# Right operands copied into PSUM from DMA'd rows instead of made by picking matmuls, and one more pair of products split by VectorE

### Which function is being tuned?

```python
e = stack([tbl_f[ids[:, f]] for f in range(48)], axis=1)      # 512 x 48 x 32
x0 = transpose(e, (0, 2, 1)); xk = x0                          # 512 x 32 x 48
for i, (W, b) in enumerate(((W0, b0), (W1, b1))):
    cross = einsum('bkf,bkg->bkfg', x0, xk).reshape(B, K, F * fv)
    z = relu(einsum('bkc,cd->bkd', cross, W) + b)              # d = 128
    if i != 1: xk, direct = split(z, 2, axis=2)                # 64 and 64
    else: direct = z
    results.append(direct)
h = concatenate([concatenate(results, axis=2).sum(axis=1), dense_ctx], axis=1)
h = maximum(h @ W_top1 + b_top1, 0); h = maximum(h @ W_top2 + b_top2, 0)
y = h @ W_top3                                                 # 512 x 1
```

### What does the change do?

The right operands of x and y no longer come from matmuls. ScalarE applies relu once to all 128 rows of the layer 0 output, the first 64 rows go to DRAM (y_dram), and SyncE's queue brings every right operand, with its rows repeated, from DRAM into a new SBUF tensor right_sb. ScalarE copies each one into its PSUM bank (take_right). The halves xs and ys, their two VectorE subtractions (low_x, low_y) and the 0/1 matrices are gone. KIND has eight P, five D and four N, where it had eight, four and five, in another order. The transposes write their columns with a stride of kt, so that both relus write in the order in which they read. The wait for left operands is cut into three semaphores, and the memory of the partial sums is smaller.

```diff
-KIND = "PNPDPNPDPNDPNPDNP"
+KIND = "PDPNPDPNDPNDPPDNP"
...
-PE_RIGHT = {0: (13, 1), 1: (14, 1), 2: (0, 0), 3: (0, 0), 4: (1, 0), 5: (4, 0), 6: (7, 0), 7: (10, 0)}
+ACT_RIGHT = {0: (10, 1), 1: (12, 1), 2: (16, 1), 3: (0, 0), 4: (2, 0), 5: (4, 0), 6: (6, 0), 7: (8, 0)}
...
-START_RIGHT = {0: (0, 3), 1: (0, 5), 2: (0, 5), 3: (0, 5), 4: (1, 4), 5: (1, 6), 6: (1, 9), 7: (1, 11)}
+START_RIGHT = {0: (0, 2), 1: (0, 4), 2: (0, 5), 3: (0, 5), 4: (1, 4), 5: (1, 4), 6: (1, 8), 7: (1, 8)}
...
+        def put_right_x(queue, t, g):
+            queue.dma_start(right_sb[:, g, :],
+                            x_dram[t % LEFTS, RIGHT[g][1], 0:V, :].unsqueeze(1).broadcast_to([V, U, COLS])) \
+                .then_inc(landed[g], 16)
...
+        def put_right_y(queue, t, g):
+            b = RIGHT[g][1]
+            queue.dma_start(right_sb[:, g, :],
+                            y_dram[t % 2, V * b:V * (b + 1), :].unsqueeze(1).broadcast_to([V, U, COLS])) \
+                .then_inc(landed[g], 16)
...
-            for t in range(TILES):
+            for s in range(-2, TILES):
+                if s >= 0:
+                    sp.wait_ge(y_ready, s + 1)
...
+                    sp.dma_start(y_dram[s % 2], y[0:HID, s % 2, :]).then_inc(y_saved, 16)
+                    sp.wait_ge(y_saved, 16 * (s + 1))
+                    for g in range(NGX, NG):
+                        if s:
+                            sp.wait_ge(right_in[g], s)
+                        put_right_y(sp, s, g)
+                t = s + 2
...
+                    for g in (0, 1, 3):
+                        sp.wait_ge(right_in[g], t)
+                        put_right_x(sp, t, g)
+                    for a in range(NA):
+                        put_left(sp, t, a)
+                for b in range(NBX):
+                    put_left_mix(sp, t, b)
...
-                    last = nc.tensor.transpose(right[0:F, ROWS_BANK, k * ns:(k + 1) * ns],
+                    last = nc.tensor.transpose(right[0:F, ROWS_BANK, k::kt],
...
-                nc.tensor.matmul(right[:, bank, :], pick[:, PICK_OF[RIGHT[g][1]], :], src, start=True, stop=True) \
-                    .then_inc(right_in[g], 1)
...
-            def low_x(t):
-                dve.wait_ge(x_hi, t + 1)
-                nc.vector.tensor_tensor(xs[HID:HID + F, t % 2, :], right[0:F, ROWS_BANK, :],
-                                        xs[0:F, t % 2, :].bitcast(F32), ALU.subtract).then_inc(x_lo, 1)
-
-            def low_y(t):
-                dve.wait_ge(y_hi, t + 1)
-                dve.wait_ge(y_full, t + 1)
-                nc.vector.tensor_tensor(ys[HID:P, t % 2, :], acc0[0:HID, :], ys[0:HID, t % 2, :].bitcast(F32),
-                                        ALU.subtract).then_inc(y_lo, 1)
...
-                nc.scalar.copy(xs[0:F, t % 2, :], right[0:F, ROWS_BANK, :]).then_inc(x_hi, 1)
+
+            def take_right(s, g):
+
+                bank = BANK[g]
+                of = s if g < NGX else s - 1
+                act.wait_ge(landed[g], 16 * (of + 1) * (NBX if RIGHT[g][1] == "mix" else 1))
...
+                nc.scalar.copy(right[:, bank, :], right_sb[:, g, :]).then_inc(right_in[g], 1)
...
-                nc.scalar.activation(ys[0:HID, t % 2, :], acc0[0:HID, :], ACT.Relu, bias=bias0[0:HID]) \
-                    .then_inc(y_hi, 1)
-                if t >= 2:
                     act.wait_ge(summed0, t // 2)
-                kt = tile_place(t)[2]
-                nc.scalar.activation(y[HID:P, t % 2, :].rearrange("p (b k) -> p k b", k=kt),
-                                     acc0[HID:P, :].rearrange("p (k b) -> p k b", k=kt), ACT.Relu,
-                                     bias=bias0[HID:P]).then_inc(y_direct, 1)
-                act.wait_ge(y_hi, t + 1)
-                nc.scalar.activation(acc0[0:HID, :], acc0[0:HID, :], ACT.Relu, bias=bias0[0:HID]).then_inc(y_full, 1)
+                    act.wait_ge(y_saved, 16 * (t - 1))
+                nc.scalar.activation(y[:, t % 2, :], acc0[:], ACT.Relu, bias=bias0[:]).then_inc(y_ready, 1)
```

More of the change, by code:

```diff
@@ L70 @@
 ACT_RELU1 = 3
-DVE_LOW_X = 16
-DVE_LOW_Y = 13
 DVE_SUM0 = 6
 DVE_SUM1 = 9
-START_RIGHT = {0: (0, 3), 1: (0, 5), 2: (0, 5), 3: (0, 5), 4: (1, 4), 5: (1, 6), 6: (1, 9), 7: (1, 11)}
+START_RIGHT = {0: (0, 2), 1: (0, 4), 2: (0, 5), 3: (0, 5), 4: (1, 4), 5: (1, 4), 6: (1, 8), 7: (1, 8)}
 START_ROWS_2 = (1, 5)
 START_X_2 = (1, 6)
-START_LOW_X_2 = (1, 8)
 START_RELU0 = (1, 2)
-START_LOW_Y = (1, 4)
 def right_place(t, g):
-    at, ahead = PE_RIGHT[g]
+    at, ahead = ACT_RIGHT[g]
     return START_RIGHT[g] if t == 1 else (t - ahead, at)
@@ L96, in x_place @@
     return START_X_2 if t == 2 else (t - 2, ACT_X)
-def low_x_place(t):
-    return START_LOW_X_2 if t == 2 else (t - 2, DVE_LOW_X)
 def relu0_place(t):
     return START_RELU0 if t == 0 else (t, ACT_RELU0)
[L107 to L111, removed]
 def tile_place(t):
@@ L178 @@
 PARTS_TO_FINISH = sum(1 for m, _ in PART_LIST if PARTS[m] < 4)
+PARTIAL = min(m for m in range(NBLK) if PARTS[m] < 4) * TPB // 2
+PARTIAL_SAMPLES = P // 2
 def build(nc, ids, bases, dense, table, w0_plain, w0_split, w1_plain, w1_split, b0, b1, wt1, bt1, wt2, bt2, wt3,
-          pick_c, factors_c, out):
+          factors_c, out):
     with ExitStack() as ctx:
@@ L201, in build @@
         ident = sb("ident", [P, P], F32)
-        pick = sb("pick", [P, NPICK, P], F32R)
-        xs = sb("xs", [P, 2, COLS], F32R)
         x_full = sb("x_full", [F, COLS], F32)
         left = sb("left", [P, LEFTS * SLOTS, COLS], F32)
+        right_sb = sb("right_sb", [P, NG, COLS], F32)
         y = sb("y", [P, 2, COLS], F32)
-        ys = sb("ys", [P, 2, COLS], F32R)
         z = sb("z", [P, 2, COLS], F32)
@@ L214, in build @@
         w_lo = sb("w_lo", [P, N0S + N1S, C], F32R)
-        sums0 = sb("sums0", [P, TILES // 2, P], F32)
-        sums1 = sb("sums1", [P, TILES // 2, P], F32)
+        sums0 = sb("sums0", [P, TILES // 2 - PARTIAL, PARTIAL_SAMPLES], F32)
+        sums1 = sb("sums1", [P, TILES // 2 - PARTIAL, PARTIAL_SAMPLES], F32)
         bias0 = sb("bias0", [P, 1], F32)
@@ L231, in build @@
         y_out = z[0:1, 0, :]
-        pick_f = sums1[:, 0:NPICK, :]
         flat = prod[:].rearrange("p r e c -> p (r e c)")
@@ L252, in build @@
         left_two = sem("left_two")
-        left_in = sem("left_in")
+        left_four = sem("left_four")
+        left_mix = sem("left_mix")
+        x_wrapped = sem("x_wrapped")
+        landed = [sem(f"landed{g}") for g in range(NG)]
         w0_in = sem("w0_in")
@@ L256, in build @@
         factors_in = sem("factors_in")
-        pick_in = sem("pick_in")
         small_in = sem("small_in")
@@ L260, in build @@
         consts = sem("consts")
-        picks = sem("picks")
         padded = sem("padded")
@@ L271, in build @@
         transposed = sem("transposed")
-        x_hi = sem("x_hi")
-        x_lo = sem("x_lo")
         right_in = [sem(f"right_in{g}") for g in range(NG)]
@@ L279, in build @@
         contracted = sem("contracted")
[L280 to L283, removed]
+        y_ready = sem("y_ready")
+        y_saved = sem("y_saved")
         z_ready = sem("z_ready")
@@ L292, in build @@
         block = ctx.enter_context(nc.Block())
-        x_dram = nc.dram_tensor("x_dram", (LEFTS, F, COLS), F32, kind="Internal").ap()
-        LEFT_DMAS = NA - 2 + NBX
+        x_dram = nc.dram_tensor("x_dram", (LEFTS, NBX, V + SHIFTS - 1, COLS), F32, kind="Internal").ap()
+        y_dram = nc.dram_tensor("y_dram", (2, HID, COLS), F32, kind="Internal").ap()
         def put_rows(queue, n, which):
@@ L305, in put_left, with put_left_mix, put_right_mix @@
         def put_left(queue, t, a):
[L306 to L315, removed]
+            b, half = divmod(a, V // U)
+            queue.dma_start(left[:, t % LEFTS * SLOTS + 1 + a, :],
+                            x_dram[t % LEFTS, b, U * half:U * (half + 1), :].unsqueeze(0).broadcast_to([V, U, COLS])) \
+                .then_inc(left_two if a < 2 else left_four, 16)
+        def put_left_mix(queue, t, b):
+            n = U * SHIFTS
+            queue.dma_start(left[n * b:n * (b + 1), t % LEFTS * SLOTS + MIX, :],
+                            x_dram[t % LEFTS, b, U:V, :].unsqueeze(1).broadcast_to([U, SHIFTS, COLS])) \
+                .then_inc(left_mix, 16)
+        def put_right_x(queue, t, g):
+            queue.dma_start(right_sb[:, g, :],
+                            x_dram[t % LEFTS, RIGHT[g][1], 0:V, :].unsqueeze(1).broadcast_to([V, U, COLS])) \
+                .then_inc(landed[g], 16)
+        def put_right_mix(queue, t, b):
+            n, src = U * SHIFTS, x_dram[t % LEFTS, b, U:V, :]
+            queue.dma_start(right_sb[n * b:n * (b + 1), RIGHT.index(("x", "mix")), :],
+                            bass.AP(src.tensor, src.offset, [[COLS, U], [COLS, SHIFTS], [1, COLS]])) \
+                .then_inc(landed[RIGHT.index(("x", "mix"))], 16)
+        def put_right_y(queue, t, g):
[3 more added lines that the diff above has]
+                .then_inc(landed[g], 16)
         @block.sync
```

(136 more changed lines are left out.)

### What did one profiled run look like?

One profiled execution on the slowest core, in us unless ns is written; L12 is line 12 of the kernel. 1 busy time (PEld: TensorE's weight loads), 2 busy tenths in 40 slices (PEclk: granted clock), 3 DMA queues, 4 the chain that ended last, 5 costly groups with the idle time before them and its releaser, 6 DMA issues.

```text
span 969.6 us, 10631 instructions
## 1 busy us (share of the span) xinstructions
PE 919.7 (95%) x3624; PEld 633.0 (65%) x3624; DVE 872.8 (90%) x788; ACT 543.9 (56%) x586; POOL 800.6 (83%) x455
## 2 busy tenths in 40 slices
PE   0469999999999999999999999999999999999988
PEld 0346667766766766776766766666667766667654
DVE  4349999999999999999999999999999999999980
ACT  1236655655655656565666665656666656565642
POOL 7668999999999999999889998898899866766741
PEclk9989999999999999999999999999999999999999
DMA  4616213343321333333123433333233423213000
GB/s 151 152 35 162 66 40 83 84 92 84 91 63 47 72 83 92 84 85 90 47 54 80 99 84 84 82 71 63 59 78 84 98 80 79 65 43 86 1 0 7
DMA packets 68518, 72.73 MB, mean 75 GB/s; under 512 B 34209, under 2 KB 37537, under 8 KB 68210
## 3 DMA queue, kind: packets, MB, share of 16 engines
q1 hardware_dynamic: 61042, 67.94, 28.0%
q0 software_dynamic: 6144, 3.16, 2.1%
q10 hardware_dynamic: 1280, 0.97, 0.4%
HBM read 65.74 MB, written 3.15 MB: 71 GB/s over the span
## 4 chain that ended last, share of the span: by engine, by line
PE 91%; DMA 2%; DVE 2%; POOL 2%; issue 1%; SPq 1%; ACT 1%; POOLq 0%; ACTq 0%; DVEq 0%
PE acc L478 27%; PE acc L489 18%; PE acc L500 18%; PE acc L490 17%; PE right L458 6%; PE right L433 3%; POOL grouped L382 1%; DVE prod L662 1%; DMA x_dram<-x_full 1%; PE right L542 1%; SPq L307 1%; DMA left<-x_dram 1%; PE pprod L550 0%; PE acc L550 0%; DVE prod_lo L667 0%
## 5 line engine op out<-in xcount | busy, mean ns | idle before, releaser
L390 POOL TENSOR_TENSOR prod_lo<-prod,prod_hi 128x1024 fp32r<-128x1024 f32 x256 | 612.4, 2400 | 111.9 <-ACT prod_hi L722 107.7
L662 DVE TENSOR_TENSOR prod<-right,left 128x1024 f32<-128x1024 f32 x416 | 490.9, 1218 | 35.2 <-PE right L458 20.4
L722 ACT CAST prod_hi<-prod 128x1024 fp32r<-128x1024 f32 x256 | 266.9, 1055 | 163.3 <-DVE prod L662 163.0
L489 PE MATMUL acc<-prod_hi,w_hi 128*128 128x512 f32 x768 | 303.5, 395 | 13.4 <-issue 7.3
L478 PE MATMUL acc<-prod,w_full 128*128 128x512 f32 x640 | 303.3, 596 | 3.4 <-DVE prod L662 2.3
L500 PE MATMUL acc<-prod_lo,w_hi 128*128 128x512 f32 x768 | 302.0, 474 | 0.0
L490 PE MATMUL acc<-prod_hi,w_lo 128*128 128x512 f32 x768 | 301.5, 393 | 0.0
L382 POOL DMA_INDIRECT grouped<-in_tables,idx x192 | 187.1, 974 | 35.5 <-issue 26.0
L500 PEld LDWEIGHTS acc<-prod_lo,w_hi 128*128 128x128 f32 x768 | 144.9, 189 | 93.9 <-issue 75.1
L478 PEld LDWEIGHTS acc<-prod,w_full 128*128 128x128 f32 x640 | 121.2, 190 | 95.0 <-issue 78.1
L489 PEld LDWEIGHTS acc<-prod_hi,w_hi 128*128 128x128 f32 x768 | 144.8, 189 | 50.4 <-issue 12.7
(11 more groups left out here) (48 smaller groups left out, 259.8 us busy)
## 6 DMA issues: line engine op xcount, KB each, us to landing
left<-x_dram SPq DMA_DIRECT2D x189, 256.0 KB, 3.6
left<-x_dram SPq DMA_DIRECT2D x95, 80.0 KB
grouped<-in_tables,idx POOLq DMA_INDIRECT x192, 2.4
x_dram<-x_full SPq DMA_DIRECT2D x32, 96.0 KB, 1.9
prod<-in_w_split SPq DMA_DIRECT2D x2, 1024.0 KB, 5.5
rows<-grouped SPq DMA_DIRECT2D x8, 192.0 KB, 4.2
rows<-grouped SPq DMA_DIRECT2D x30, 48.0 KB, 3.4
left<-x_dram ACTq DMA_DIRECT2D x3, 256.0 KB, 4.4
```

What stands on the lines that cost most here:

```text
L390: nc.gpsimd.tensor_tensor(prod_lo[:, n % SPLIT_RING], prod[:, RING_NO[s, j] % RING], prod_hi[:, n % SPLIT_RING].bitcast(F32), ALU.subtract) \
L489: nc.tensor.matmul(acc, w_hi[:, 2 * w + e, :], hi, start=(j in (0, NP0) and e == 0), stop=False)
L662: nc.vector.tensor_tensor(prod[:, n % RING], r, two, ALU.mult).then_inc(multiplied, 1)
L722: nc.scalar.copy(prod_hi[:, n % SPLIT_RING], src).then_inc(hi_ready, 1)
```

### How fast was the old version?

| | before |
|---|---|
| median of 3 runs | 971.33 us |
| profiled execution | 971.45 us, span 969.6 us |
| PE busy | 919.7 us (95%) |
| DVE busy | 872.8 us (90%) |
| POOL busy | 800.6 us (83%) |
| ACT busy | 543.9 us (56%) |
| moved by DMA | 72.73 MB, mean 75 GB/s |

### Did it help?

The kernel now needs 5.3% more time.

The kernel after takes 1024.0 us (median of 4 runs, 1020.12 to 1025.5) against 971.64 us before in the same rounds: ratio 1.0531, 95% interval 1.0495 to 1.0566. It is 5.3% slower. 957 us had been forecast.

A forecast was written before the change was run, and what follows sets the result against it. VectorE was to become the bound at 26.75 us a tile, plus 0.5 allowed for ScalarE: 27.25, so 0.45 x 32 = 14 us less, start zero. 971.3 - 14 = 957 us, 8 times in 10 between 944 and 974.

The forecast's parts named there:

- TensorE no longer the bound: TensorE per tile: from 27.7 us to 25.5 us, with the picking matmuls deleted and one native pair turned split.
- the same prices: TensorE time per tile: 1.75 us for each native pair, 1.35 us for each split pair, 0.9 us for transposes.
- VectorE the new bound: VectorE per tile: 26.9 us less 1.37 for x and y low halves, plus 1.22 for a fifth: 26.75 us.
- 0.5 us a tile allowed for ScalarE's order: Allowance for in-order copies awaiting DMA or a late relu, holding up VectorE's high half; makes a tile 27.25 us.
- ScalarE's work, estimated at 21 us a tile: ScalarE from 16.9 us: eight copies and one high half more, less x and y halves; not a bound.
- 0.45: Forecast gain in us per tile, from 27.7 to 27.25 us; times 32 tiles gives 14 us.
- The start counted as zero: Kernel start: shorter wait for left operands in the second multiply against y operands' DRAM trip, counted as 0 us.
- the 14 us: Total forecast gain over the kernel: 0.45 us a tile x 32 tiles.
- the sum: Whole kernel: 971.3 us before, less 14 us from the tiles and zero for the start, gives 957 us.
- The way to the other side: Copies behind DMAs in ScalarE's queue stall VectorE 1.5 us a tile: 28.2 us, kernel about 987; slower given 0.14.

### Why was the prediction wrong?

**The main cause, and the step that failed.** The kernel became 52 us slower because the change also moved the DMA copies rows<-grouped, which bring each tile's gathered rows to TensorE's transposes. The prediction has no term for them: it took it that what feeds a tile's transposes stays on time, and gave no reason. In the kernel before, SyncE ran ahead through its list without a wait for the output of layer 0 (y): the copies for tile 4 were issued at 102.38 us, some 10 us before ScalarE copied out the transposed rows (x_full, 112.58 us). The new list has the copies for tile s + 2 in the turn of tile s, behind the wait for relu's y of that tile, its store to DRAM, the landing of the store and four loads of 256 KB. At tile 20 they are issued at 602.25 us, 1.2 us before TensorE's transposes want them, and land 7.1 to 7.3 us later. TensorE takes its list in order, so it stands still; ScalarE, in order too, stands at x_full; VectorE's low halves stand behind ScalarE. TensorE waited 63.2 us in eleven such stops behind the one of the start. With the copies issued at the head of SyncE's turn, and nothing else changed, the kernel took 957.4 us instead of 1024.0. That is 66.6 us, more than the whole loss of 52 us. With a late issue put into the kernel before, without the new traffic, it took 28.5 us more.

The Trainium skill's page "DMA: Bandwidth & Descriptors" (section "Anatomy of one DMA — SWDGE (gpsimd) path") says that "DMA engines do not wait on semaphores": a wait is served by the sequencer that issues, ahead of the dispatch. The trace agrees: the copies appear in the queue at 602.25 us, behind the loads that the landing of the y store let go at 599.67 us, and SyncE did not wait there for their gathers; its one wait for gathers, 16.5 us, is at the start.

**TensorE no longer the bound: right.** The prediction gave 25.5 us a tile for TensorE, from 27.7. In a tile of the kernel after without a stop (550.93 to 577.53 us) it is busy 25.66 us. With one pair made native again the same prices give 5 x 1.75 + 12 x 1.35 + 0.9 = 25.85 us, and most tiles of that kernel from tile 17 on, bound by TensorE, took 25.9 to 26.0 us.

**VectorE the new bound: right for the second half of the tiles only.** 26.75 us of work a tile was forecast. With the row copies early VectorE is busy 530.99 us in 540 us, in which it makes 100 low halves, five to a tile: 26.5 us a tile. With one of the five given back (pair j = 5 native) as well, the kernel took 941.0 instead of 957.4 us, and TensorE was busy 538.2 of 540 us. But in tiles 10 to 15 both kernels took 27.1 us a tile, while from tile 16 on it was 26.8 against 26.2 us. In tiles 10 to 15 GpSimd had next to no wait: eight low halves of 2.40 us and about seven gathers of 0.96 us a tile, with about 0.16 us ahead of each gather, fill 27.0 us. The prediction does not name GpSimd. It read the whole stretch from a row of 660 to 840 us, where GpSimd (the last busy time in such a row) is busy 145.88 of 180 us; from 300 to 480 us of the kernel before it is 164.28:

```profile
300.00:480.00 180.00, 180.00 (x736) 125.53 (x736) 171.97 (x155) 107.49 (x118) 164.28 (x95) 1.00 0.31 74
```

**0.5 us a tile allowed for ScalarE's order: not borne out.** It was put down for copies that wait for their DMA. They do not: ScalarE's copies of right operands waited 0.0 us from 300 to 840 us, with the row copies late or early. ScalarE's work, estimated at 21 us a tile, is 375.08 / 20 = 18.8 us. With the row copies early, tiles 4 to 31 took (854.54 - 96.00) / 28 = 27.09 us each against 27.93 before (28.2 up to tile 15, then 27.8, where the prediction started from 27.7 for all). That is 0.84 us less a tile, not 0.45: 23.5 us over 28 tiles.

**The start counted as zero: wrong by 11 us.** With the row copies early, the x_full of tile 3 came at 96.00 us, before at 84.59. VectorE's first product starts at 40.3 instead of 36.2 us, its first product of tile 1 at 60.1 instead of 52.6 (it waits 7.8 us for left operands, whose DMAs stand behind right operands of tile 0), and the first one with y at 78.3 instead of 66.7; it waits 5.25 us for ScalarE's copy of the y operand, which now comes by way of DRAM. These are readings of the traces; no run took them apart.

**What the 14 us were worth.** With the row copies early the kernel takes 957.4 us, 14 us less than before, as the sum said. That agreement is partly luck: 23.5 us gained in the steady tiles, 1.9 us at the end, less 11.4 us at the start, where the sum had 14 and 0. The sum held for a kernel in which the row copies keep their lead; this one does not keep it.

**The way to the other side** was named wrongly as well: a stall of 1.5 us at every tile through ScalarE's copies. The real one comes at every second or fourth tile, makes most of these intervals 4 to 7 us longer, and enters through TensorE. ScalarE's order only passed it on.

**The clock** fell with the stall and did not cause it; how much of the loss is its own was not measured apart. TensorE was idle 6.9 us from 603.4 us, and then ran at the granted clock of 0.50, the 1.2 GHz level, until about 616 us; the interval from there to the next tile took 28.2 us where undisturbed ones take 26.6 to 27.2. The page "TensorE: Matmul & The Clock Gate" of the Trainium skill (What's actually happening) gives 1.2 GHz as the state of an array that has been idle; the trace agrees, with 0.63 us a matmul against 0.39. With the row copies early the granted clock in the steady stretch is 1.00, with no other change.

What stays open: with the row copies ahead of the four loads but behind the y store the kernel took 969.2 us, so some 12 us are left to the y wait, the store and the loads right behind, and no run splits them. Tile 4 stays long (32.2 us) even with the copies at the head of the turn; TensorE waits 2.9 us for rows there, since SyncE's whole list runs late at the start, and the rest was not taken apart.

### What carries over to other kernels?

When a queue that ran ahead gets a wait for something of the current step, every transfer issued behind it in that queue loses its lead, also those the change does not mention. List all DMAs of the queue, with the time from issue to need before, and set against it the new waits plus the bytes now queued ahead. Put transfers whose source is ready earlier ahead of the wait, and large loads with slack behind small ones without. Then see which engine bounds an undisturbed step, and do it for each phase of the kernel: with the row copies early, the fifth low half on VectorE cost 16.4 us in all, but nothing in the tiles where GpSimd, with its gathers, took longest.

### What did the runs show of the hardware?

- A copy's time from issue to landing was longer where large loads were issued just ahead of it on the same queue. The 48 KB row copies landed in 2.1 to 2.4 us (median of each part) when issued ahead of four loads of 256 KB, and in 3.5 to 4.4 us behind them; those of 192 KB took 3.4 to 7.2 us ahead of the loads and 5.4 to 7.3 us behind them.
- Doubling the DMA traffic (72.7 to 144.0 MB, to 163 GB/s in the steady stretch) did not lengthen the products on VectorE: 1217 ns each with the row copies early against 1218 before.
- TensorE ran at the lower clock after a 6.9 us stop, and the stretch at the granted clock of 0.50 went on for nearly 6 us in which TensorE was busy almost throughout. After a stop of 3.0 us, in the kernel before with its row copies held back, the granted clock was still 1.00. Three windows of the kernel after (length, busy time of PE, PEld, DVE, ACT and POOL, granted clock, DMA share, GB/s):

```profile
603.40:610.30 6.90, 0.04 (x1) 0.00 (x0) 6.90 (x8) 1.01 (x1) 4.30 (x4) 0.68 1.11 125
...
612.00:614.00 2.00, 2.00 (x6) 1.57 (x5) 0.00 (x0) 2.00 (x4) 0.97 (x1) 0.50 0.06 11
...
616.00:618.00 2.00, 2.00 (x7) 1.03 (x6) 2.00 (x2) 1.33 (x2) 1.85 (x2) 0.96 0.09 27
```

VectorE is still busy while TensorE stands (6.90 of 6.90 us) and stops only once its lead is used up, from about 611.4 us: here the stop of one engine is seen on another 8 us later.
